# Attention scores of a head pair in 64-row halves of TensorE, with future keys zeroed on GpSimd

## The diff under test

- The two heads of a pair lie in rows 0 to 63 and 64 to 127 of q_rows and k_rows (3 x 16 rows of parts and the rows for the maximum; the products of the two low parts are no longer in S2). Their score products are issued one behind the other, on the two halves of TensorE's rows, into the two banks of s1 or s2.
- Five units become three rounds: one of 2 x 512 columns, one of 2 x (128 + 384), or 2 x (384 + 128), and one of 2 x 256. A round uses both banks, and each round waits until the maxima (S1) or the exponentials (S2) of the round before are done.
- VectorE takes one reduction for both heads, ScalarE one exponential for both heads.
- S1 keeps its mask, as products of 64 rows (128 and 64 columns). S2 has none: GpSimd zeroes the future keys in probs with affine_select, four in a step, placed between its operations h_scaled and rstd; PV waits for them.
- Stacking the rows takes six DMAs where it took four, the maxima's rows four where they took two.

```diff
+S1_ROUNDS = [[(3, 0)], [(0, 0), (2, 128)], [(1, 0)]]
+S2_ROUNDS = [[(0, 0)], [(1, 0), (3, 384)], [(2, 0)]]
...
+            def future_keys(st, u):
+                if not st.has("S2"):
+                    return
+                q = (st.s - 2) % 8
+                if st.number("S2") * ROUNDS + u >= 1:
+                    pool.wait_ge(gated, (st.n("S2") * ROUNDS + u).value)
+                pool.wait_ge(exp_done, (st.n("S2") * ROUNDS + (u + 1)).value)
+                pool.tensor_tensor(idle[:, 2:3], idle[:, 0:1], idle[:, 1:2], ALU.add).then_inc(gated, 1)
+                for jk, _ in S2_ROUNDS[u]:
+                    ap = probs[:, q % 4, :, PROBS_AT[jk]:PROBS_AT[jk] + P]
+                    last = pool.affine_select(out=ap, in_=ap, compare_op=ALU.is_ge, fill=0.0, base=0, pattern=[[0, 2], [1, P]],
+                                              channel_multiplier=-1)
+                last.then_inc(cleared, 1)
...
-                    pe.wait_ge(s1_max, (st.n("S1") * 5).value)
...
-                elif u >= 2:
-                    pe.wait_ge(s1_max, (st.n("S1") * 5 + (u - 1)).value)
-                for a, i, at in S1_UNITS[u]:
-                    hd = 2 * q + a
+                pe.wait_ge(s1_max, (st.n("S1") * ROUNDS + u).value)
+                for i, at in S1_ROUNDS[u]:
                     keys = (i + 1) * P
-                    pe.matmul(bank[:, at:at + keys], q_rows[0:66, hd, i * P:(i + 1) * P], k_rows[0:66, hd, 0:keys], start=True, stop=False)
-                    last = pe.matmul(bank[:, at + i * P:at + keys], ident_bf[:, :], mask_q[:, :], start=False, stop=True)
+                    for a in range(2):
+                        rows = slice(64 * a, 64 * a + K1)
+                        pe.matmul(s1[:, a, at:at + keys], q_rows[rows, q, i * P:(i + 1) * P], k_rows[rows, q, 0:keys], start=True, stop=False)
+                    for a in range(2):
+                        rows = slice(64 * a, 64 * a + 64)
+                        pe.matmul(s1[:, a, at + i * P:at + keys], ident_half[rows, 0, :], mask_q[rows, :], start=False, stop=False)
+                    for a in range(2):
+                        rows = slice(64 * a, 64 * a + 64)
+                        last = pe.matmul(s1[:, a, at + i * P + 64:at + keys], ident_half[rows, 1, :], mask_q[rows, 0:64], start=False, stop=True)
...
-                elif u >= 2:
-                    pe.wait_ge(exp_done, (st.n("S2") * 5 + (u - 1)).value)
-                for a, jk, at in S2_UNITS[u]:
-                    hd = 2 * q + a
+                pe.wait_ge(exp_done, (st.n("S2") * ROUNDS + u).value)
+                for jk, at in S2_ROUNDS[u]:
                     qs = SEQ - jk * P
-                    pe.matmul(bank[:, at:at + qs], k_rows[0:KR, hd, jk * P:(jk + 1) * P], q_rows[0:KR, hd, jk * P:SEQ], start=True, stop=False)
-                    last = pe.matmul(bank[:, at:at + P], ident_bf[:, :], mask_k[:, :], start=False, stop=True)
+                    for a in range(2):
+                        rows = slice(64 * a, 64 * a + K2)
+                        last = pe.matmul(s2[:, a, at:at + qs], k_rows[rows, q, jk * P:(jk + 1) * P], q_rows[rows, q, jk * P:SEQ], start=True, stop=True)
...
+                values(st, 1)
                 by_query(st, 1)
-                values(st, 1)
                 by_key(st, 1)
                 values(st, 2)
-                by_query(st, 2)
-                by_key(st, 2)
                 values(st, 3)
-                by_query(st, 3)
...
-                by_key(st, 3)
-                down(st, 0, 2)
-                by_query(st, 4)
-                by_key(st, 4)
-                down(st, 2, KF)
+                by_query(st, 2)
+                by_key(st, 2)
+                down(st, 0, KF)
                 gate(st, 0)
...
+                act.activation(probs[:, q % 4, :, first:first + wide], s2[:, :, 0:wide], ACT.Exp, scale=score_mul).then_inc(exp_done, 1)
...
+                for i, at in S1_ROUNDS[u]:
+                    last = dve.tensor_reduce(s_max[:, n % 2, :].rearrange("p (a i) -> p a i", i=TILES)[:, :, i],
+                                             s1[:, :, at:at + (i + 1) * P], X_AXIS, ALU.max)
```

More of the change, by code:

```diff
@@ L51 @@
 PARTS = ((0, 0), (0, 1), (1, 0))
-S1_UNITS = [[(0, 3, 0)], [(0, 0, 0), (0, 2, 128)], [(0, 1, 0), (1, 1, 256)], [(1, 3, 0)], [(1, 0, 0), (1, 2, 128)]]
-S2_UNITS = [[(0, 0, 0)], [(0, 1, 0), (0, 3, 384)], [(0, 2, 0), (1, 2, 256)], [(1, 0, 0)], [(1, 1, 0), (1, 3, 384)]]
+S1_ROUNDS = [[(3, 0)], [(0, 0), (2, 128)], [(1, 0)]]
+S2_ROUNDS = [[(0, 0)], [(1, 0), (3, 384)], [(2, 0)]]
+PROBS_AT = {0: 0, 1: 512, 3: 896, 2: 1024}
+ROUNDS = 3
 class Count:
@@ L219, in macaron_kernel @@
     VW = 32
-    KR = 4 * DH + 4
+    PAIRS = HEADS // 2
+    K1, K2 = 3 * DH, 3 * DH + 2
+    PSPAN = SEQ + 3 * P + 2 * P + P
     assert SEQ == 512 and D == 256 and F % (NCH * 8) == 0 and D == HEADS * DH
@@ L279, in macaron_kernel @@
         k_parts = sb("k_parts", [P, 2, SEQ], F16)
-        q_rows = sb("q_rows", [KR, HEADS, SEQ], F16)
-        k_rows = sb("k_rows", [KR, HEADS, SEQ], F16)
+        q_rows = sb("q_rows", [P, PAIRS, SEQ], F16)
+        k_rows = sb("k_rows", [P, PAIRS, SEQ], F16)
         v_aug = sb("v_aug", [P, 2, TILES, HEADS, VW])
@@ L285, in macaron_kernel @@
         m_lo = sb("m_lo", [2 * TILES, P], F16)
-        probs = sb("probs", [P, 4, 5, SEQ])
+        probs = sb("probs", [P, 4, 2, PSPAN])
         oT_un = sb("oT_un", [P, SEQ])
@@ L298, in macaron_kernel @@
         ident = sb("ident", [P, P])
-        ident_bf = sb("ident_bf", [P, P], BF16)
+        idle = sb("idle", [P, 3])
         ident_16 = sb("ident_16", [P, P], F16)
+        ident_half = sb("ident_half", [P, 2, P], BF16)
         mask_q = sb("mask_q", [P, P], BF16)
-        mask_k = sb("mask_k", [P, P], BF16)
         cst = sb("cst", [P, 32])
@@ L312, in macaron_kernel @@
         w_undo = [cst[:, 24 + c:25 + c] for c in range(7)]
-        g_bank = psum("g_bank", [P, 512])
-        u_bank = psum("u_bank", [P, 512])
+        s1 = psum("s1", [P, 2, 512])
+        s2 = psum("s2", [P, 2, 512])
         tra = psum("tra", [P, 512])
@@ L330, in macaron_kernel @@
         made, drawn = sem("made"), sem("drawn")
+        DRAWN = 8
         w_top, w_topped = sem("w_top"), sem("w_topped")
@@ L353, in macaron_kernel @@
         bounced = [sem("bounced0"), sem("bounced1")]
+        cleared, gated = sem("cleared"), sem("gated")
         m_rows, pv_full, pv_taken = sem("m_rows"), sem("pv_full"), sem("pv_taken")
@@ L371, in macaron_kernel @@
         straight = [store[:, at + D * c:at + D * (c + 1)] for c in range(4 * KD)]
-        assert at + D * 4 * KD <= 4 * 5 * SEQ
+        assert at + D * 4 * KD <= 4 * 2 * PSPAN
         w_tile = lambda n: store[0:w_tiles[n][1], w_place[n]:w_place[n] + (D if w_tiles[n][0] < 2 else F)]
@@ L428, in stack @@
                 settle()
-                for r, part in enumerate(((0, 0, 1, 1), (0, 1, 0, 1))[a]):
-                    sp.dma_start((q_rows, k_rows)[a][DH * r:DH * (r + 1), 8 * half:8 * half + 8, :],
-                                 bounce[a, half].rearrange("(h d) l t -> l d h t", d=DH)[part]).then_inc(stacked[half], 16)
+                for r, part in enumerate(((0, 0, 1), (0, 1, 0))[a]):
+                    for c in range(2):
+                        at = 64 * c + DH * r
+                        sp.dma_start((q_rows, k_rows)[a][at:at + DH, 4 * half:4 * half + 4, :],
+                                     bounce[a, half].rearrange("(h c d) l t -> l c d h t", c=2, d=DH)[part, c]).then_inc(stacked[half], 16)
             def step(st):
@@ L450, in step @@
                     settle()
-                    for r, m in ((66, m_hi), (67, m_lo)):
-                        sp.dma_start(q_rows[r:r + 1, 2 * q:2 * q + 2, :].rearrange("o a (i t) -> o (a i) t", t=P),
-                                     m[:, :]).then_inc(m_rows, 16)
+                    for r, m in ((K1, m_hi), (K1 + 1, m_lo)):
+                        for a in range(2):
+                            sp.dma_start(q_rows[64 * a + r:64 * a + r + 1, q, :].rearrange("o (i t) -> o i t", t=P),
+                                         m[TILES * a:TILES * (a + 1), :]).then_inc(m_rows, 16)
                 stack(st, 0, 0)
@@ L463, in _ @@
         def _(pool):
-            blank = [(ident[:, :], 0.0), (ident_bf[:, :], 0.0), (mask_q[:, :], 0.0), (mask_k[:, :], 0.0), (eps, 1e-5),
-                     (neg_half, -0.5), (q_rows[64:KR, :, :], 0.0), (k_rows[64:KR, :, :], 256.0), (h_parts[:, :, :, :], 0.0), (ident_16[:, :], 0.0),
+            blank = [(ident[:, :], 0.0), (ident_half[:, :, :], 0.0), (mask_q[:, :], 0.0), (k_rows[96:P, :, :], 256.0), (eps, 1e-5),
+                     (neg_half, -0.5), (k_rows[32:64, :, :], 256.0), (idle[:, :], 0.0), (h_parts[:, :, :, :], 0.0), (ident_16[:, :], 0.0),
                      (v_aug[:, :, :, :, :], 0.0), (v_aug[:, :, :, :, DH:DH + 1], 1.0)]
@@ L469, in _ @@
                 pool.wait_ge(made, n + 1)
[L471 to L474, removed]
```

(51 more changed lines are left out.)

23 lines of the change are left out of this document (6 added, 17 removed).

## What the kernel has to compute

```python
def _L0_attn_ref(x, W_Q, W_K, W_V, W_o):
    Q, K, V = (heads(W_Q), heads(W_K), heads(W_V))
    scores = jnp.einsum('bhqd,bhkd->bhqk', Q, K) / D_HEAD ** 0.5
    causal = jnp.triu(jnp.full((S, S), -jnp.inf, dtype=scores.dtype), k=1)
    probs = jax.nn.softmax(scores + causal, axis=-1)
    out = jnp.einsum('bhqk,bhkd->bhqd', probs, V)
    return out.transpose(0, 2, 1, 3).reshape(B, S, D_MODEL) @ W_o

x = x + 0.5 * _L0_ffn_ref(_layernorm(x), w_gate, w_up, w_down)
x = x + _L0_attn_ref(_layernorm(x), W_Q, W_K, W_V, W_o)
x = x + 0.5 * _L0_ffn_ref(_layernorm(x), w_gate, w_up, w_down)
```

## Baseline

| | |
|---|---|
| time, median of 3 runs | 4326.84 us (4325.94 to 4328.22) |
| span of the profiled execution | 4327.2 us |
| TensorE matmul busy | 3723.6 us, 86% |
| VectorE busy | 3614.5 us, 84% |
| ScalarE busy | 2843.9 us, 66% |
| GpSimd busy | 1930.9 us, 45% |
| chain that ended last | PE 62%, DVE 12%, issue 11%, ACT 9%, POOL 4% |
| granted TensorE clock | 0.9 or more of full speed in each fortieth of the span but two early ones |
| GpSimd idle before the first rstd operation (L483), until VectorE's mean_var | 887.6 us |

### Its profile

One profiled execution on the slowest core, in us unless ns is written; L12 is line 12 of the kernel. 1 busy time (PEld: TensorE's weight loads), 2 busy tenths in 40 slices (PEclk: granted clock), 3 DMA queues, 4 the chain that ended last, 5 costly groups with the idle time before them and its releaser, 6 DMA issues.

```text
span 4327.2 us, 99674 instructions
## 1 busy us (share of the span) xinstructions
PE 3723.6 (86%) x30756; PEld 2360.9 (55%) x30756; DVE 3614.5 (84%) x10322; ACT 2843.9 (66%) x4652; POOL 1930.9 (45%) x2326
## 2 busy tenths in 40 slices
PE   1688988989889898888999898898989989889886
PEld 0345555555555555555555555555555555555553
DVE  6668888888888888888888888888888888888875
ACT  2356666766667666666767676676666777676663
POOL 2324444444444444444444444444444444444423
PEclk9789999999999999999999999999999999999997
DMA  1111111111111111111111111111111111111110
GB/s 35 30 31 32 31 33 40 39 39 25 40 24 39 40 39 32 31 31 34 39 39 39 26 39 24 40 39 39 26 37 25 39 39 40 33 32 34 24 37 9
DMA packets 140813, 145.43 MB, mean 34 GB/s; under 512 B 22880, under 2 KB 123616, under 8 KB 140256
## 3 DMA queue, kind: packets, MB, share of 16 engines
q1 hardware_dynamic: 140256, 138.55, 14.5%
HBM read 87.10 MB, written 50.33 MB: 32 GB/s over the span
## 4 chain that ended last, share of the span: by engine, by line
PE 62%; DVE 12%; issue 11%; ACT 9%; POOL 4%; DMA 1%; DVEq 1%; ACTq 0%; SPq 0%; POOLq 0%
PE mix L675 12%; PE pv_bank L658 7%; PE mix L539 7%; PE g_bank L539 5%; PE s_bank L539 4%; PE s_bank L559 4%; PE s_bank L577 4%; PE trb L594 3%; PE tra L594 2%; PE g_bank L577 2%; PE u_bank L559 2%; PE u_bank L539 2%; ACT hT L789 2%; DVE s_max L997 2%; PE s_bank L578 1%
## 5 line engine op out<-in xcount | busy, mean ns | idle before, releaser
L997 DVE TENSOR_REDUCE s_max<-s_bank 128x1 f32<-128x256 f32 (+3 forms) x1280 | 559.2, 470 | 103.8 <-PE s_bank L560 98.6
L675 PE MATMUL mix<-wd_p,hT 128*128 128x256 f16 (+1 forms) x4608 | 633.3, 279 | 6.4 <-ACT hT L789 3.4
L483 POOL TENSOR_TENSOR rstd<-mean_var,cst 128x1 f32<-128x1 f32 x384 | 146.7, 382 | 1033.6 <-DVE mean_var L1099 887.6
L784 ACT ACTIVATE probs<-s_bank,cst 128x512 f32<-128x512 f32 x768 | 533.4, 695 | 102.3 <-PE s_bank L578 99.7
L675 PEld LDWEIGHTS mix<-wd_p,hT 128*128 128x128 f16 (+1 forms) x4608 | 415.3, 99 | 146.4 <-issue 60.4
L997 DVE TENSOR_REDUCE s_max<-u_bank 128x1 f32<-128x128 f32 (+2 forms) x768 | 368.6, 508 | 147.1 <-PE u_bank L560 146.6
L502 POOL TENSOR_TENSOR h_scaled<-h,h_rec 128x704 f32<-128x704 f32 x256 | 354.7, 1386 | 272.5 <-DVE h_rec L1062 271.8
L559 PE MATMUL s_bank<-k_rows,q_rows 66*128 66x256 f16 (+3 forms) x1280 | 349.2, 314 | 127.7 <-DVE h L1011 69.6
L490 POOL TENSOR_TENSOR h_parts<-h_q,h_mul_hi 128x704 f16<-128x704 f16 x256 | 364.1, 1422 | 203.6 <-DVE h_mul_lo L1130 203.6
L490 POOL TENSOR_TENSOR z_parts<-z_q,z_mul_hi 128x256 f16<-128x256 f16 x256 | 157.5, 615 | 576.1 <-DVE z_mul_lo L1047 576.1
L658 PE MATMUL pv_bank<-probs,v_aug 128*32 128x512 f32 (+3 forms) x4096 | 386.1, 449 | 32.2 <-issue 32.2
(11 more groups left out here) (199 smaller groups left out, 9995.6 us busy)
## 6 DMA issues: line engine op xcount, KB each, us to landing
q_rows<-bounce SPq DMA_DIRECT2D x256, 128.0 KB, 3.7
k_rows<-bounce SPq DMA_DIRECT2D x256, 128.0 KB, 3.7
x_in<-in_L_attn_x_dram SPq DMA_DIRECT2D x128, 128.0 KB, 2.0
bounce<-q_parts SPq DMA_DIRECT2D x64, 256.0 KB, 2.1
bounce<-k_parts SPq DMA_DIRECT2D x64, 256.0 KB, 2.1
out_dram<-y_out SPq DMA_DIRECT2D x128, 128.0 KB, 2.3
q_rows<-m_hi SPq DMA_DIRECT2D x256, 2.0 KB
q_rows<-m_lo SPq DMA_DIRECT2D x256, 2.0 KB
```

What stands on the lines that cost most here:

```text
L675: last = pe.matmul(mix[:, 0:D], hT[0:f_rows[c], n % 2, c, a, :], wd_p[0:f_rows[c], c, b, :], start=(c == 0 and p == 0), stop=(c == KF - 1 ...
L784: act.activation(probs[:, q % 4, u, :], (s2_bank, g_bank)[u % 2][:, :], ACT.Exp, scale=score_mul).then_inc(exp_done, 1)
L997: last = dve.tensor_reduce(s_max[:, n % 2, TILES * a + i:TILES * a + i + 1], (s1_bank, u_bank)[u % 2][:, at:at + (i + 1) * P], X_AXIS, ALU ...
```

## Expected

It took a step of about 16.4 us as a loop of nearly gapless TensorE, with some steps bound by VectorE. Some 0.4 us saved in each of 256 steps, 110 us, gave 4215 us, range 4110 to 4345.

## Measured

Change in run time: +3.1%.

The changed kernel takes 4458.78 us (median of 4 runs, 4454.03 to 4466.26) against 4327.12 us before: a ratio of 1.0309, 95% interval 1.0294 to 1.0323. It is 132 us slower, where 112 us less were forecast.

The account below looks back on a forecast made before the run.

Parts of the forecast that it names:

- The prices of the work on VectorE, ScalarE and GpSimd: Per step: reductions from 3.62 to about 3.3 us, exponentials from 3.5 to about 3.0, GpSimd's selects 2.5 us.
- the first two reductions: VectorE's, ahead of h_rec: twice as long, making h_scaled and ScalarE's h_abs about 0.8 us later.
- later waits on VectorE mostly absorb: Behind h_rec in a step: later waits on VectorE mostly take up the 0.8 us delay of h_scaled and h_abs.
- the verdict: GpSimd's four selects, an estimate of 2.5 us, fit barely into its idle time before rstd.
- the rival: Single bank set puts VectorE and ScalarE waits on TensorE's path, selects delay rstd; step 0.3 us longer, 4400 us; slower 0.24.
- TensorE's saving: Score and mask products with row halves side by side: 1.6 us less a step, 410 us in 256, not all reaching the end.
- the steps with Q, K or V products: Steps of the loop with these projections: a gain of about 1 us each.
- the steps with an output projection: Steps with an output projection and a transposed normalised tile: unchanged within 0.2 us.
- first picture: TensorE nearly gapless from first score product to last up product, then waiting 1.1 to 1.3 us for VectorE's products h.

## Looking back

### Why the prediction was wrong

The forecast was 4215 us, 112 us faster; the kernel became 132 us slower. The prices of the work on VectorE, ScalarE and GpSimd held. What failed is what they are worth on the path, and the clock.

A sequence takes eight steps of the pipeline. In each, VectorE makes h_rec, the reciprocals of the scales of the hidden tile h, behind the first two rounds of maxima. GpSimd needs it for h_scaled, VectorE needs that for h_lift, and GpSimd's h_parts comes behind. In the last of the eight steps TensorE computes the Q product of the next sequence. It waits for aT, which stands in VectorE's program behind z, the normalised tile; z waits for GpSimd's rstd.

**The main cause: the long second reduction ahead of h_rec.** The forecast said that the first two reductions, twice as long and ahead of h_rec, would make h_scaled and h_abs about 0.8 us later and that "later waits on VectorE mostly absorb" it. That is the step that failed. The h_rec reciprocal starts 0.6 to 2.2 us later in every step, 1.35 us in the mean over the steps. The reductions ahead of it take 2.59 us instead of 1.52, and the waits for the scores ahead of them 0.77 us instead of 0.48. GpSimd's wait ahead of h_scaled grew from 272.5 to 477.8 us in all. In most steps little of it reaches h_lift. The step with the Q product has no second normalisation and hardly a wait on VectorE to absorb it (0.1 us ahead of h_lift and 0.2 us between it and z, before). There h_lift came 0.4 us later, and this turned an overlap over: z started after GpSimd's h_parts instead of before it and took 1.42 us on average instead of 0.40. TensorE then waited 73.4 us in all for aT, against 10.7 us before. That step grew from 16.52 to 19.10 us, 2.58 of the 3.94 us that a sequence lost. With the second round of maxima put behind the h_rec chain, and nothing else altered, h_rec came 2.1 us earlier in that step, z took 0.40 us, the step took 16.62 us and the kernel 4390.9 us: 68 of the 132 us.

**The selects: the verdict held, the rival's half on them did not.** The forecast let GpSimd's four selects, which it put at 2.5 us without a row, fit "barely" into its idle time; GpSimd got 2.5 us more. Added to the kernel before on tiles of their own they cost nothing (4326.7 us). Left out of the changed kernel, with the future keys not zeroed, they gave 26 us, and left out of the one with the maxima moved nothing (4390.5 for 4390.9 us). They cost only where h_scaled is already late. The forecast priced each shift by itself and did not see that it leads to collisions of VectorE and GpSimd.

**TensorE's saving was real, smaller than forecast, and eaten up.** It was put at 1.6 us a step. Pairs do run side by side, two 512-column products in 0.21 us, and TensorE's busy time fell by 189 us. The table parts a sequence on TensorE (us, from the profiled executions). It is an estimate: busy time in stretches with a granted clock of 0.50 counts half as work, and the other half stands in the second column.

| | work at the full clock | added by the lower clock | idle | sum |
|---|---|---|---|---|
| before | 108.8 | 5.8 | 13.3 | 127.9 |
| changed kernel | 99.2 | 9.6 | 23.1 | 131.9 |
| second maxima later | 98.9 | 10.2 | 21.3 | 130.5 |
| the same, first by-key scores three times | 103.0 | 6.9 | 19.2 | 129.1 |

The work fell by 9.6 us, 1.2 us a step instead of 1.6. Idle time grew by 9.8 us and what the lower clock adds by 3.8 us. In the step with the Q product alone the work fell by 1.4 us, idle time grew by 2.3 us and the clock's part by 1.7 us. The forecast gave the steps with Q, K or V products about 1 us each. Besides the one just named, the one with Q and K gained 0.28 us, the ones with K alone and with V lost 0.38 and 0.66 us. One of the steps with an output projection gained 1.11 us, where no gain was expected.

The forecast's first picture, TensorE nearly without a gap until a wait for the products h, holds in 54 of the 256 steps. In three of the four with an output projection TensorE waited for aT instead, 2.1 to 2.4 us, so that less work there only meant more waiting. The waits of the kernel before (us in total, times, longest):

```profile
PE s_bank L559 <- DVE h L1011: 69.6, 54, 2.3
PE tra L586 <- DVE aT L980: 201.2, 91, 2.4
PE s_bank L577 <- ACT probs L784: 25.4, 59, 0.7
PE g_bank L577 <- ACT probs L784: 8.1, 45, 0.2
PE s_bank L577 <- DMA q_rows<-m_lo: 8.5, 4, 3.0
```

and of the changed kernel:

```profile
PE tra L613 <- DVE aT L1001: 240.9, 91, 3.4
PE s L605 <- ACT probs L807: 84.9, 218, 1.2
PE s L605 <- DMA q_rows<-m_lo: 59.6, 62, 5.8
```

The rival said that the single set of banks puts every wait on TensorE's path, 4400 us with late selects. The wait of the by-key scores for exponentials did grow, from 33.5 to 84.9 us. The wait for the DMAs of the maxima's rows, of which the change issues four where there were two, grew from 8.5 to 59.6 us; the forecast gave them no term.

**The clock was left out of the sum.** The mean granted clock went from 0.940 to 0.911. By the table what the lower clock adds grew by 3.8 us a sequence, some 120 us in 32 sequences, an estimate, and nearly as much as the whole loss. Eighteen matmuls of the down product took 2.2 us at a granted clock of 1.00 and 4.1 us at 0.50 in one and the same kernel. Issuing one pair of score products three times, in the kernel with the maxima moved, raised the clock from between 0.905 and 0.908 to between 0.925 and 0.931, and the time fell from 4390.9 to 4374.3 us, a gain that the scatter of the runs does not make certain. The clock is no cause by itself: it fell where TensorE had less work and longer waits.

**What stays open.** The best kernel of the study is still 47 us above the one before. In its profiled execution the step without any projection lost most (17.12 for 15.38 us). In it TensorE waits for the maxima of the round before (1.19 us on average, 0.66 before), for the DMAs of the maxima's rows (0.59 us), for ScalarE's hT (0.48 us), and runs part of the step at the lower clock. A kernel with fewer such DMAs, or with rounds on alternating banks, wasn't tried, so these parts are read from the trace and not separated.

### What to carry to other kernels

Pairing two heads into one round saves instructions, but it doubles the unit that everything behind it in an engine's order waits for. Before merging, look at what stands right behind the merged operation in that engine's program and who waits for it: here a 1.29 us reduction stood ahead of a small chain that fed GpSimd, ScalarE and then VectorE again, and its order alone was worth 68 us. Buffers that were alternated and are now taken together can turn a consumer's latency into waits of TensorE (for exponentials 33.5 to 84.9 us here, not tested alone). Give the clock a term too: here less work and longer waits went together with 3.8 us more a sequence at the lower clock. When a small slip decides which of VectorE and GpSimd starts first, price both orders from the trace (0.40 and 1.45 us here) rather than the mean; the kernel before had both, in z and za.

### What the runs showed of the hardware that was not expected

- A VectorE scalar operation of 128x256 (z) takes 0.40 us when it starts 0.15 us ahead of a GpSimd tensor operation and 1.45 us when it starts 0.07 us behind one. GpSimd can be the late one too: its power of a single column takes 0.55 us, and took 1.47 us where it ran beside VectorE's 128x704 operation with two inputs in SBUF.
- More TensorE work did not make a kernel slower: 0.43 us of repeated products a step moved the mean granted clock of the profiled executions from 0.905 to 0.931 and the median from 4390.9 to 4374.3 us, a fall within the scatter of the runs.
- Seven GpSimd operations a step, some 2.2 us of its busy time, cost nothing that can be measured in the kernel before (ratio 1.0000, 0.9991 to 1.0010).
- In the kernel before every second step with the Q product is about 2.5 us longer (mostly 15.4 and 17.9 us in turn), with TensorE, VectorE and ScalarE idle at once for 2.3 to 2.7 us and nothing released by another engine. The loop body holds two sequences, so this may be the loop's turn back; no run here looked into it.
